# A selective-scan block on one core: the lead ahead of the first scan is put in a new order

## The chip, the cores and the metric

One core of a Trainium2 chip runs the whole program; the other cores are idle. The metric is the device time of one execution in microseconds (us). The kernel before took 762.43 us as the median of 3 runs (761.95 to 764.49).

## The reference

Two batches of 2048 tokens with 256 features. Six vectors per batch (shift, scale and gate of two halves) come from `silu(c) @ wmod`. Cut to what matters:

```
mod = (silu(c) @ wmod).reshape(2, 6, 1, 256)            # sa, ca, ga, sb, cb, gb
ga, gb = sign(g) * max(|g|, 0.25)                        # bounded away from zero
h  = layernorm(x) * (1 + ca) + sa
u  = silu(conv3(layer_norm(h) @ in_proj.T))              # 96 channels
delta = softplus(u @ dt_part ...) * 0.001 ; B, C = parts of u @ x_proj.T
state[t] = exp(delta*A) * state[t-1] + delta*B*u ; y = sum(state * C) + u*D
x  = x + ga * (y @ out_proj.T + h)
h  = layernorm(x) * (1 + cb) + sb
x  = x + gb * (shared expert(h) + routed expert of 8, top 1 (h))
```

## The kernel before, in words

The tokens are 32 tiles of 128. A *unit* i is two tiles, one of each batch (`tiles`), so there are 16 units. The sequence is cut into `NC` = 4 chunks of 512 tokens. Channels (96) of the two batches are packed into 128 + 64 partitions, called X = 0 and X = 1. The scan of one chunk is 24 tiles of 128x512: 16 state indices for X = 0, then 8 for X = 1.

Each engine has its instruction list written out by hand, and semaphores tie the lists together. An engine does its list strictly in order, so a wait holds everything behind it. There are three parts:

1. **The lead**, everything before the first scan. A unit goes: `unit_h` (VectorE: first layer norm with modulation, statistics of the second), `unit_root` (GpSimd: power -0.5), `unit_nm` (VectorE), `unit_z` (ScalarE: normalise), `unit_t` (TensorE: transposes), `unit_zev` (ScalarE), `unit_in` (TensorE: in_proj), `unit_xev` (ScalarE). Units 0 to 4 are needed for the convolution of chunk 0 (`conv(0, X)`, each 3 taps). Then five *items* follow (`item`, `item_out`): the B rows, the C rows, the rank-6 delta rows, and the two delta projections. `split_first`, `split_copy` and `split_second` cut the B rows into bfloat16 parts. `step_size` (ScalarE: Abs, Relu, Exp), `log_in` (VectorE), `logs` (ScalarE: Ln), `step_sum` and `step_u` (VectorE) make the step size and its product with u. `decays` (ScalarE: Exp) makes the decay of a scan tile, `bcast_B` (TensorE) its B rows.
2. **The walks.** `walk(slot, c, n)` runs 24 slots; slot j scans tile j of chunk c (`scan_tile`: multiply L1173, scan L1180), and beside it the projections and step sizes of chunk n and, from chunk 1 on, the feed-forward half of chunk c-1. The first walk (c = 0) also does the remaining units (`unit_of`: one every second slot, from unit `WALK_U` on) and cuts the weights of the shared expert into two bfloat16 parts.
3. **The end**: the last feed-forward tiles and the routed expert.

What in the lead of before the change touches:

- The residual is prepared by GpSimd: `unit_gated(i)` (L527, L530) computes R = R + ga * H for the two tiles of unit i. Only when all four of chunk 0 are through (the counter `r0` reaches 8, L753) may ScalarE start `step_size`, since the step sizes are written into the place of H.
- ga needs the second column block of `wmod` (1 MB, `WM[:, :, CH:3*CH]`, L427), transfer, four products `mods(b, 1..2, bank)`, copies out (L1122 to L1125) and `bound_gate` (L1030 to L1035). The three `woutT` transposes (L1738) and their six copies (L1116) come before.
- GpSimd's list before `gates`: one power over units 0 to 4 (L546), five `unit_root`, then one power over the other 11 units (L546 again), which waits for `rv1`, that is for VectorE's `stats_x(5, 16)` (L985, L989, L991), which stands behind `bound_gate` in VectorE's list. Only then come `unit_gated(0)` and (1), `split_first(0)`, `unit_root(5)`, `unit_gated(2)`, `split_second(0)`, `unit_gated(3)`.
- TensorE waits for all small transfers of the SP queue (`sm`) before the transposes of the in_proj weights (L1486); ScalarE and TensorE wait for all small transfers of ScalarE's queue (`sa`).
- Units 5 and 6 are done in the lead, and `WALK_U` = 7.

Of the kernel before, what the change touches and what calls it, by code (L numbers as in the profile page):

```python
# [41 lines left out]
WALK_U = 7  # L42
# [9 lines left out]
ITEMS = 5  # L52
assert NTILE == 3 * U
# [38 lines left out]
def adaln_block(nc, x, lnw, lnb, inW, convw, convb, xW, dtW, dtb, alog, dpar, outW, rW, guW, dnW,  # L92
                sgW, suW, sdW, cond, wmod, consts, selc, out):
    ctx = ExitStack()
    with ctx:
# [97 lines left out]
        dg = carve(3, 2, P)  # L193
# [16 lines left out]
        def Hflat(t0, n):  # L210
# [16 lines left out]
        names = ("z0 crd xh xr ids hot tk mev gates ex wl ab rt xa xb sm sa cn wm0 wm1 cst sl "  # L227
# [4 lines left out]
                 "oh rk pos smx stn sco hs3 xe rt8 lg8 ht5 htv5 gu5 sg5 a5 at5 atv5 y5 yv5 yb5 ysd0 ysd1").split() + [f"xt{i}" for i in range(NBUF)] + [f"xg{i}" for i in range(NBUF)] + [f"cs{i}" for i in range(NCS)] + "pi pv gg atl htl atl5 htl5 rin0 rin1 gat whi wlo wst0 wst1 wrl".split()  # L232
# [119 lines left out]
        SMALL = {"sm": 0, "sa": 0}  # L352
# [40 lines left out]
        def _(sp):  # L393
            def small(dst, src):
                sp.dma_start(dst, src).then_inc(S["sm"], 16)  # L395
                SMALL["sm"] += 16
# [13 lines left out]
            small(inR[0:DI, 0, :], inW)  # L410
            small(inR[DI:P, 1, :], inW[0:D1A, :])
            small(inR[0:D1B, 2, :], inW[D1A:DI, :])
            small(inR[D1B:P, 2, :], inW[D1A:DI, :])
# [13 lines left out]
            sp.dma_start(WM[:, :, CH:3 * CH], wv[:, :, CH:3 * CH]).then_inc(S["wm1"], 16)  # L427
            sp.dma_start(SELF[0:SR, :], selc).then_inc(S["sl"], 16)
            for b in range(B):
                sp.dma_start(R[:, b * NU + LEAD_U:(b + 1) * NU, :], xv[:, b, LEAD_U:NU]).then_inc(S["xb"], 16)  # L430
# [17 lines left out]
            def rows_c(n):  # L448
                sp.wait_ge(S["pv"], n * ITEMS + 2)
                sp.dma_start(crows[n * B * NS:(n + 1) * B * NS, :], bc[0:B * NS, 1, :]).then_inc(S["crd"], 16)  # L450
# [63 lines left out]
        def _(gp):  # L514
# [18 lines left out]
            def split_first(n):  # L533
                gp.wait_ge(S["pv"], n * ITEMS + 1)
                gp.wait_ge(S["hp"], n + 1)
                nc.gpsimd.tensor_tensor(spl[0:SR, :], bc[0:SR, 0, :], parts(n, SR), ALU.subtract).then_inc(S["sp0"], 1)
# [5 lines left out]
            for g0, g1 in ((0, B * LEAD_U), (B * LEAD_U, NT)):  # L542
                gp.wait_ge(S["rv1"], 1 + (g0 > 0))
                if g0 == 0:
                    gp.wait_ge(S["ax"], 1)
                nc.gpsimd.tensor_tensor(rsx[:, g0:g1], rsx[:, g0:g1], expo[:, g0:g1], ALU.pow).then_inc(S["sq1"], 1)  # L546
                if g0 == 0:
                    for i in range(LEAD_U):
                        unit_root(i)
# [26 lines left out]
            def slot(c, n, j):  # L576
# [74 lines left out]
        def _(act):  # L651
# [1296 lines left out]
```

## Time and profile before

| | |
|---|---|
| median of 3 runs | 762.43 us |
| the profiled execution's own time | 764.13 us |
| its span, first to last instruction | 762.3 us |
| busy: PE / VectorE / ScalarE / GpSimd | 600.8 / 559.7 / 336.7 / 425.7 us |
| mean granted TensorE clock | 0.921 |
| first scan starts | 110.79 us |
| 25th scan (first of the second walk) starts | 205.59 us |

The span is some 2 us shorter than the execution's own time, because the time before the first and behind the last instruction isn't in it. The shares of the page (PE 79% of the span) are means over parts with different limits: the page's 40 slices show PE at 2 to 7 tenths over the first 110 us and at 9 over the last 200.

### The profile page before, as it was taken

To read this page: it belongs to the slowest core of one execution; us is meant where nothing else is said; L and a number is where in the kernel's file an instruction comes from. 1 tells how busy PE (TensorE), PEld (TensorE's weight loads), DVE (VectorE), ACT (ScalarE), POOL (GpSimd) and SP (SyncE) were. 2 spreads that over 40 slices of the span, in tenths; PEclk is the share of its full clock that TensorE was granted. 3 is DMA by queue.
4 is the path that set the end of the run, shared out by engine and by line. 5 is a ranking of instruction groups with operands and counts; after the bars stand their busy time and mean duration, and the time that the engine had idled before them with its cause. 6 is when DMAs were issued, how large, how long until landed. Compare 5 with 4: busy or idle time off the path is not lost.

```text
span 762.3 us, 11063 instructions
## 1 busy us (share of the span) xinstructions
PE 600.8 (79%) x3187; PEld 356.5 (47%) x3232; DVE 559.7 (73%) x1130; ACT 336.7 (44%) x704; POOL 425.7 (56%) x431
## 2 busy tenths in 40 slices
PE   2577046787778768998678879989869999999994
PEld 1443033444333224454344545656546666666662
DVE  4657569897887787888989997756964666666663
ACT  0233345667754556647655347245213333333330
POOL 1103717674589846997566678151017766666622
PEclk9599557999888689999999999999989999999998
DMA  6801102322356644456476545972214222222310
GB/s 164 253 1 40 47 0 83 96 75 92 94 155 205 199 128 139 134 160 195 138 232 195 181 167 183 406 321 84 84 44 136 91 84 87 76 84 89 85 41 9
DMA packets 58157, 96.76 MB, mean 127 GB/s; under 512 B 11976, under 2 KB 29651, under 8 KB 56980
## 3 DMA queue, kind: packets, MB, share of 16 engines
q1 hardware_dynamic: 49540, 81.32, 32.8%
q0 software_dynamic: 5616, 14.43, 6.5%
q10 hardware_dynamic: 2944, 0.30, 0.3%
q8 instruction: 30, 0.49, 0.3%
q14 instruction: 27, 0.22, 0.1%
HBM read 70.58 MB, written 26.35 MB: 127 GB/s over the span
## 4 chain that ended last, share of the span: by engine, by line
PE 48%; DVE 20%; issue 13%; POOL 8%; ACT 5%; DMA 2%; SPq 2%; DVEq 0%; POOLq 0%; ACTq 0%
PE PS L1631 9%; PE PS L1632 8%; PE PS L1630 8%; PE PS L1573 5%; DVE WR L1180 5%; PE PS L1637 3%; DVE PS L1173 3%; POOL WR L566 3%; PE PS L1616 2%; PE PS L1516 2%; PE PS L1564 2%; PE PS L1508 2%; POOL tmp L527 2%; SPq L395 1%; PE PS L1624 1%
## 5 line engine op out<-in xcount | busy, mean ns | idle before, releaser
L566 POOL TENSOR_TENSOR WR<-WR 128x512 f32<-128x512 f32 x96 | 123.8, 1293 | 75.4 <-DVE WR L1180 69.2
L1180 DVE TENSOR_TENSOR_SCAN WR<-WR,PS 128x512 f32<-128x512 f32 x96 | 122.9, 1280 | 15.5 <-issue 5.4
L1573 PE MATMUL PS<-WR,CST 128*128 128x512 f32 x192 | 110.5, 659 | 2.9 <-POOL WR L566 2.6
L797 ACT ACTIVATE WR<-H,WR 128x512 f32<-128x512 f32 x96 | 68.6, 716 | 41.3 <-DVE WR L1180 41.0
L1564 PE MATMUL PS<-WR 96*128 96x512 bf16 x96 | 40.5, 424 | 58.3 <-DVE WR L1180 56.7
L1446 DVE TENSOR_TENSOR av<-sg,PS 128x512 f32<-128x512 f32 x39 | 26.8, 688 | 64.6 <-ACT sg L952 64.6
L612 POOL DMA_INDIRECT H<-xs,idin x39 | 39.5, 1012 | 60.5 <-DVEq L1355 48.9
L629 POOL DMA_INDIRECT out<-yb,idout x39 | 39.3, 1009 | 51.0 <-DVE yb L1460 31.8
L1173 DVE TENSOR_TENSOR PS<-H,PS 128x512 f32<-128x512 f32 x96 | 65.7, 684 | 0.0
L952 ACT ACTIVATE sg<-PS 128x512 f32<-128x512 f32 x39 | 23.3, 597 | 85.6 <-PE PS L1632 85.6
L1631 PE MATMUL PS<-WR,hT 128*128 x156 | 59.4, 381 | 1.2 <-issue 0.2
L1632 PE MATMUL PS<-WR,hT 128*128 x156 | 59.2, 379 | 0.0
L1630 PE MATMUL PS<-WR,hT 128*128 x137 | 51.9, 379 | 0.0
L1564 PEld LDWEIGHTS PS<-WR 96*128 96x128 bf16 x96 | 9.6, 100 | 89.5 <-DVE WR L1180 80.9
L1508 PE MATMUL PS<-av,WR 128*128 128x128 f32 x192 | 31.2, 324 | 21.9 <-ACT av L704 15.7
L1637 PE MATMUL PS<-CST,av 128*128 128x128 f32 x284 | 43.3, 276 | 4.0 <-DVE aT L1426 3.7
L1573 PEld LDWEIGHTS PS<-WR,CST 128*128 128x128 f32 x192 | 39.8, 211 | 12.7 <-POOL WR L566 6.1
L619 POOL DMA_INDIRECT H<-xr,idin x39 | 37.9, 972 | 11.9 <-issue 11.9
L1508 PEld LDWEIGHTS PS<-av,WR 128*128 128x128 f32 x192 | 29.0, 233 | 32.1 <-ACT av L704 25.8
L1630 PE MATMUL PS<-WR,aT 128*128 x156 | 42.5, 273 | 1.1 <-DVE yb L1457 1.1
L1637 PEld LDWEIGHTS PS<-CST,av 128*128 128x128 f32 x284 | 35.0, 142 | 16.7 <-DVE av L1420 4.6
L1631 PE MATMUL PS<-WR,aT 128*128 x156 | 42.5, 273 | 0.0
(259 smaller groups left out, 1539.4 us busy)
## 6 DMA issues: line engine op xcount, KB each, us to landing
WR<-crows SPq DMA_DIRECT2D x64, 192.0 KB, 3.3
WR<-wsp SPq DMA_DIRECT2D x8, 1536.0 KB, 14.2
WR<-crows SPq DMA_DIRECT2D x64, 128.0 KB, 3.2
WR<-in_L_ffn_gate_up_proj SPq DMA_DIRECT2D x32, 256.0 KB, 3.3
wsp<-yb SPq DMA_DIRECT2D x24, 256.0 KB, 2.0
wsp<-WR SPq DMA_DIRECT2D x24, 256.0 KB, 2.1
WR<-crows SPq DMA_DIRECT2D x64, 64.0 KB, 3.5
WR<-in_L_ffn_down_proj SPq DMA_DIRECT2D x16, 256.0 KB, 3.0
```

The source lines that it names most:

```text
L566: nc.gpsimd.tensor_tensor(g[:, k % 2, :], hs[:, k % NH, :], cs[:, k % NCS, :], ALU.mult).then_inc(S["g"], 1)
L612: gp.indirect_dma_start(out=H[:, t % NBUF, :], out_offset=None, in_=xs[:, :], in_offset=bass.IndirectOffsetOnAxis(ap=idin[:, t:t + 1], axi ...
L797: nc.scalar.activation(dA[:, k % 2, :], dl(c, X), ACT.Exp, scale=Apar[:, i:i + 1]) \
L1173: ch.link(V.tensor_tensor(PS[:, i % 2, :], ww(c, X), PS[:, i % 2, :], ALU.mult))
L1180: V.tensor_tensor_scan(hs[:, k % NH, :], dA[:, k % 2, :], PS[:, i % 2, :], state[:, i:i + 1], ALU.mult, ALU.add).then_inc(S["sc"], 1)
L1508: last = T.matmul(PS[:, 7, X * P:(X + 1) * P], winT[:, m, k, :], zT[:, i % 2, b, k, :], start=(j == 0), stop=(j == n - 1))
L1564: T.matmul(PS[:, i % 2, :], sel[0:SR, i, :], parts(c, SR), start=True, stop=True) \
L1573: T.matmul(PS[:, 3, :], ident, g[:, (c * NTILE + i) % 2, :], start=(i in (0, NA)), stop=(i in (NA - 1, NTILE - 1))).then_inc(S["y"], 1)
L1630: T.matmul(o, lhs[:, 0, k, :], wh(k), start=(k == 0), stop=False)
L1631: T.matmul(o, lhs[:, 0, k, :], wl(k), start=False, stop=False)
L1632: last = T.matmul(o, lhs[:, 1, k, :], wh(k), start=False, stop=(k == n - 1))
L1637: last = T.transpose(PS[:, 6, k * P:(k + 1) * P], av[:, p, k * P:(k + 1) * P], ident)
```

## The change

On all five lists, with no change to what is computed:

- SP queue: the second part of `wmod` goes to ScalarE's queue, directly behind the out_proj rows. The other rows of x come as unit 5 first (`xb`), then the selection matrix, then units 6 to 15 (`xc`). The in_proj rows have a semaphore of their own (`s1`), and so have the tap and parameter rows of ScalarE's queue (`s2`).
- TensorE: `mods(b, 1)` stand before the bias products; `mods(b, 2)` stand behind the items of chunk 0. The `woutT` transposes go to slots 1 and 3 of the first walk. Item order is now delta rows, B, delta projection 0, C, delta projection 1. Unit 6 leaves the lead.
- VectorE: `unit_h(0)` before the copies of `winT`; fewer, wider copies; statistics in three groups (units 0 to 4, unit 5, units 6 to 15); the ga copies and `bound_gate` directly behind unit 4; `bound_gate` in 4 instead of 6 instructions; the bound of gb in slot 5 of the first walk; `step_sum` and `step_u` of X = 1 in its slots 1 and 2.
- GpSimd: the tap diagonals `dg` (one 128x768 multiply in place of VectorE's six); `unit_gated(0..3)` ahead of the split; the third power behind it; `woutT` times ga (`scale_out`) in slot 5.
- ScalarE: `step_size` in three pieces; for chunk 0 Abs and Exp come before the wait for `r0`, and each X has its own wait.
- First walk: ten units (`WALK_U` = 6), the items, splits and conversions two or so slots later.

```diff
-WALK_U = 7
+WALK_U = 6
+GROUPS = ((0, LEAD_U), (LEAD_U, WALK_U), (WALK_U, NU))
+STEP_X1, BOUND_GB, SCALE_OUT = 1, 5, 5
+OUT_T, OUT_ROWS = (1, 3), 10
-SILU, ABS, LOG_IN, LOG, STEP, STEP_U = 1, 16, 17, 18, 19, 20
-CONV_AT = {0: (7, 8), 1: (17, 20), 2: (17, 20)}
-ITEM_AT = {0: (10, 11, 12, 13, 14), 1: (2, 5, 8, 11, 14), 2: (2, 5, 8, 11, 14)}
-SPLIT_AT = {0: 12, 1: 4, 2: 4}
-ROWS_C_AT = {0: 14, 1: 12, 2: 12}
+ABS, LOG_IN, LOG, STEP, STEP_U = ({0: a, 1: b, 2: b} for a, b in ((18, 16), (19, 17), (20, 18), (21, 19), (21, 20)))
+CONV_AT = {0: (9, 10), 1: (17, 20), 2: (17, 20)}
+CONV_NEXT = {0: (19, 22), 1: (17, 20)}
+ITEM_AT = {0: (12, 13, 14, 15, 16), 1: (2, 5, 8, 11, 14), 2: (2, 5, 8, 11, 14)}
+SPLIT_AT = {0: 15, 1: 7, 2: 7}
+ROWS_C_AT = {0: 17, 1: 13, 2: 13}
...
# GpSimd
-            for g0, g1 in ((0, B * LEAD_U), (B * LEAD_U, NT)):
-                gp.wait_ge(S["rv1"], 1 + (g0 > 0))
...
+            roots_x(0)
+            for i in range(LEAD_U):
+                unit_root(i)
+            gp.wait_ge(S["s2"], 16 * TAP_DMAS)
+            nc.gpsimd.tensor_tensor(dg, ident.unsqueeze(1)...
+            roots_x(1)
             gp.wait_ge(S["gates"], 1)
             unit_gated(0)
             unit_gated(1)
-            split_first(0)
             unit_root(LEAD_U)
             unit_gated(2)
+            unit_gated(3)
+            split_first(0)
             split_second(0)
-            unit_gated(3)
-            unit_root(LEAD_U + 1)
+            roots_x(2)
...
# ScalarE
+            def step_max(n, X):
+                act.wait_ge(S["r0"], U * n + U // 2 * (X + 1))
+                act.wait_ge(S["z1"], U * n + U // 2 * (X + 1))
+                nc.scalar.activation(dl(n, X), vz[:, X, :], ACT.Relu).then_inc(S["mx"], 1)
...
-            item_out(0, 0, 0)
-            item_out(0, 1, 1)
-            item_out(0, 2, 3)
+            item_out(0, I_DT, 5)
+            item_out(0, I_B, 3)
+            item_out(0, I_D0, 0)
+            step_abs(0, 0)
+            step_exp(0, 0)
             split_copy(0)
-            item_out(0, 3, 5)
-            item_out(0, 4, 0)
+            item_out(0, I_C, 5)
+            item_out(0, I_D1, 1)
+            step_abs(0, 1)
+            step_exp(0, 1)
             unit_z(5)
-            step_size(0)
+            step_max(0, 0)
+            step_log(0, 0)
+            step_max(0, 1)
+            step_log(0, 1)
             unit_zev(5)
+            decays(0, 0)
             unit_xev(5)
-            logs(0)
...
# VectorE, behind unit_nm(4)
-            v.wait_ge(S["sa"], SMALL["sa"])
-            for k in range(3):
-                for X in range(2):
-                    ch.inc(V.tensor_scalar(dg[:, k, X, :], ident, par[:, X, k:k + 1], None, ALU.mult))
...
+            v.wait_ge(S["xb"], 16 * B)
+            stats_x(*GROUPS[1])
             v.wait_ge(S["mev"], 1)
+            mods_out(1, 0, 1)
             bound_gate(MODA[:, :, GA, :])
             v.sem_inc(S["gates"], 1)
+            unit_h(5)
...
# TensorE
             pe.wait_ge(S["e0"], 1)
+            pe.wait_ge(S["wm1"], 16)
+            mods(0, 1, 0)
+            mods(1, 1, 1).then_inc(S["mev"], 1)
+            pe.wait_ge(S["sm"], SMALL["sm"])
...
+            item(0, I_DT, 5)
+            item(0, I_B, 3)
+            pe.wait_ge(S["e1"], 2)
+            item(0, I_D0, 0)
+            item(0, I_C, 5)
+            item(0, I_D1, 1)
+            pe.wait_ge(S["pv"], I_D0 + 1)
+            mods(0, 2, 3)
+            mods(1, 2, 0).then_inc(S["mev"], 1)
             unit_t(5)
             unit_in(5)
...
+            bcast_B(0, 0)
             pe.wait_ge(S["pv"], ITEMS)
-            bcast_B(0, 0)
             bcast_B(0, 1)
-            unit_t(6)
-            unit_in(6)
             walk(slot, 0, 1)
```

## Rows read from the trace of the kernel before

**Rows 1.** Busy time by stretch: stretch, length, busy time of each engine, PEclk, DMA share, GB/s.
```profile
0.00:110.80 110.80, 52.28 (x198) 32.05 (x199) 66.33 (x220) 33.41 (x59) 27.28 (x31) 0.78 0.30 87
110.80:205.60 94.80, 71.97 (x258) 37.76 (x257) 84.30 (x154) 59.88 (x128) 57.92 (x58) 0.88 0.27 83
205.60:762.30 556.70, 476.58 (x2734) 286.73 (x2778) 409.04 (x758) 243.38 (x519) 340.45 (x343) 0.96 0.44 142
```

**Rows 2.** Chain that ended last, in order of time: start, length, what.
```profile
44.48 25.01 issue
69.53 5.28 POOL WR L546
...
90.76 1.15 ACT WR L756 x2
...
110.79 1.28 DVE WR L1180
```

**Rows 3.** Timeline of the start: start, length, engine, line, what; last the wait.
```profile
10.37 5.61 PE L1474 MATMUL PS<-H,WR 128*128 128x512 f32 x8 [10.37 <-DMA H<-in_L_wmod]
16.33 0.48 SPq L427 DMA_DIRECT2D H<-in_L_wmod  x1
...
20.66 1.11 PE L1486 MATMUL PS<-CST,H 128*128 128x128 f32 x6 [4.68 <-DMA H<-in_L_attn_x_proj_W]
...
23.32 0.87 DVE L1001 SCALAR_TENSOR_TENSOR H<-R,WR,PS 128x256 f32<-128x256 f32 x2 [0.16 <-DVE WR L1076]
...
26.13 0.70 POOL L521 TENSOR_TENSOR rs<-rs,expo 128x2 f32<-128x2 f32 x1 [10.89 <-DVE rs L1018]
```

**Rows 4.** DMA issues: what, queue, count, KB each, median us to landing.
```profile
R<-in_L_attn_feat_patch SPq DMA_DIRECT2D x2, 1408.0 KB, 16.2
...
H<-in_L_wmod SPq DMA_DIRECT2D x1, 1024.0 KB, 6.5
```

**Rows 5.** Timeline, units 1 to 3 of the lead.
```profile
33.27 0.57 ACT L704 ACTIVATE av<-PS 128x512 f32<-128x512 f32 x1
...
39.03 1.58 PE L1508 MATMUL PS<-av,WR 128*128 128x128 f32 x12 [1.29 <-ACT WR L712]
...
40.45 0.60 PE L1496 MATMUL PS<-CST,sg 128*128 128x128 f32 x4
...
49.95 0.62 ACT L712 ACTIVATE WR<-PS,WR 128x128 f32<-128x128 f32 x2
```

**Rows 6.** Timeline of PE: convolution, items, and the transposes of unit 5.
```profile
59.83 5.39 PE L1516 MATMUL PS<-WR 128*128 128x512 f32 x12 [0.81 <-ACT WR L712]
66.09 5.46 PE L1526 MATMUL PS<-WR 128*96 128x512 f32 x12 [0.87 <-ACT WR L719]
72.23 1.98 PE L1529 MATMUL PS<-WR 12*128 12x512 f32 x4 [0.68 <-ACT WR L740]
...
95.94 2.93 PE L1508 MATMUL PS<-av,WR 128*128 128x128 f32 x12 [9.33 <-ACT av L704]
```

**Rows 7.** Timeline of the lead's second half, all engines.
```profile
57.67 0.42 DVE L1031 TENSOR_SCALAR aT<-WR 128x512 f32<-128x512 f32 x1
...
76.13 1.40 POOL L530 TENSOR_TENSOR R<-R,tmp 128x256 f32<-128x256 f32 x2
...
77.90 0.95 DVE L1031 TENSOR_SCALAR aT<-MODB 128x512 f32<-128x512 f32 x1
...
84.36 1.08 ACT L696 ACTIVATE sg<-H,nm,rs 128x256 f32<-128x256 f32 x2
...
99.55 1.28 ACT L766 ACT_TABLE_LOAD   x1
...
100.84 1.15 ACT L766 ACTIVATE WR<-WR 128x512 f32<-128x512 f32 x2
```

**Rows 8.** DVE's groups in 110.8 to 205.6: count, busy, mean ns, idle before.
```profile
L1180 DVE TENSOR_TENSOR_SCAN WR<-WR,PS 128x512 f32<-128x512 f32 x25 | 32.0, 1280 | 12.3 <-issue 5.4 <-ACT WR L797 4.5 <-DVE PS L1173 1.6
L1173 DVE TENSOR_TENSOR PS<-H,PS 128x512 f32<-128x512 f32 x24 | 16.4, 685 | 0.0
```

More of the change, by code:

```diff
@@ L426, in _ @@
             small(xR[RK:2 * RK, 2, 1, 0:D1B], xW[0:RK, D1A:DI])
[L427 to L430, printed above, removed]
+            for i0, i1, which in ((LEAD_U, WALK_U, "xb"), (WALK_U, NU, "xc")):
+                for b in range(B):
+                    sp.dma_start(R[:, b * NU + i0:b * NU + i1, :], xv[:, b, i0:i1]).then_inc(S[which], 16)
+                if which == "xb":
+                    sp.dma_start(SELF[0:SR, :], selc).then_inc(S["sl"], 16)
             def fetch(n):
@@ L582, in slot @@
                     unit_gated(i)
+                if c == 0 and j == SCALE_OUT:
+                    scale_out()
                 if n is not None and j == SPLIT_AT[c]:
@@ L993, in unit_h @@
             def unit_h(i):
[L995 to L998 removed]
+                if i == OUT_ROWS:
+                    v.wait_ge(S["wo"], 2)
+                for m in range(3):
+                    if i == GROUPS[m][0]:
+                        v.wait_ge(S["sq1"], m + 1)
                 n0 = ch.n
@@ L1058, in pro_slot, with step_sum @@
-            def pro_slot(c, n, j):
-                if j == LOG_IN:
-                    log_in(n)
-                if j == STEP:
-                    step_sum(n)
-                if j == STEP_U:
-                    step_u(n)
+            def step_sum(n, X):
+                v.wait_ge(S["mx"], n * 2 + X + 1)
+                v.wait_ge(S["sp"], n * 2 + X + 1)
+                ch.link(V.tensor_tensor(dl(n, X), dl(n, X), cv[:, X, :], ALU.add))
+                V.tensor_tensor(dl(n, X), dl(n, X), et[:, X, :], ALU.subtract).then_inc(S["dlt"], 1)
@@ new lines, in step_u, with pro_slot @@
+            def step_u(n, X):
+                v.wait_ge(S["dlt"], n * 2 + X + 1)
+                v.wait_ge(S["u"], n * 2 + X + 1)
+                ch.link(V.scalar_tensor_tensor(ww(n, X), dl(n, X), 0.001, uu(n, X), ALU.mult, ALU.mult))
+            def pro_slot(c, n, j):
+                if j == LOG_IN[c]:
+                    log_in(n)
+                for X in range(2):
+                    if j == STEP[c]:
+                        step_sum(n, X)
+                    if j == STEP_U[c]:
+                        step_u(n, X)
+                if c == 0 and j == STEP_X1:
+                    step_sum(0, 1)
+                if c == 0 and j == STEP_X1 + 1:
+                    step_u(0, 1)
+                if c == 0 and j == BOUND_GB:
+                    bound_gate(MODB[:, :, GB - 3, :])
@@ L1144, in _ @@
             log_in(0)
-            unit_h(6)
-            step_sum(0)
-            step_u(0)
-            unit_nm(6)
+            v.wait_ge(S["mev"], 2)
+            mods_out(2, 3, 0)
+            step_sum(0, 0)
+            step_u(0, 0)
             def aggregate(which, rvs):
@@ L1687, in ffn_slot, with out_transposes @@
                             lambda k: wdn(WSl, k, batch(u)), (S["atl"], q + u + 1)).then_inc(S["y3"], 1)
+            def out_transposes(ms):
+                for m in ms:
+                    for k in range(KD):
+                        last = T.transpose(PS[:, 5, ((m % 2) * KD + k) * P:((m % 2) * KD + k + 1) * P], outR[:, k, m, :], ident)
+                last.then_inc(S["wo"], 1)
             def slot(c, n, j):
@@ L1715, in _ @@
             last.then_inc(S["w0"], 1)
+            unit_t(0)
             for m, n in ((0, SR), (1, SR)):
```

268 lines of the change are left out of this document (121 added, 147 removed).

## The prediction

> **What bounds the kernel now.** I read the busy time by stretch first. The first 110.8 us hold no scan, and no engine is busy for more than 66 of them (VectorE 66.33, PE 52.28) [rows 1]; so this stretch is bound by order, not by work. In the second stretch, the first walk, VectorE is busy 84.30 of 94.8 us [rows 1]: near a bound. Then I read the chain of waits for the lead. Its largest piece is 25.01 us of "issue" from 44.48 on, and behind it GpSimd's power of 5.28 us [rows 2]. The timeline shows that the power waits for VectorE's statistics, which stand in VectorE's list behind the out-projection copies, the modulation copies and the gate. GpSimd, idle for 25 us, then does four gated units of 2.8 us each (L530's half is 1.40 [rows 7]) and the split, and only at 90.76 does ScalarE start the step sizes [rows 2]. The first scan starts at 110.79 [rows 2]. The remaining 556.7 us [rows 1] have the same work in both kernels.
>
> **The new lead, step by step (times from the span's start).**
>
> *Start.* The first modulation products end at 15.98 [rows 3]. The in_proj transposes were held until 20.66 by transfers of x_proj rows [rows 3]; with a semaphore of their own they run at 16.0 to 17.1. VectorE scales PSUM to 16.8, does `unit_h(0)`, 2.7 us (from 23.32 to the root that it releases at 26.13 it is 2.81, of which 0.1 is the hand-over [rows 3]), and two wide PSUM copies, estimated 1.1: 20.7.
>
> *Second modulation column.* Eight products took 5.61 us from a cold start [rows 3], so 20.7 to 26.4. Its transfer landed after 6.5 us [rows 4]. It is now issued near 9.2 (an estimate: 4.2, where ScalarE begins, and nine issues of some 0.55) instead of 16.33 [rows 3]: landed by 16, not late. The parameter rows behind it on ScalarE's queue move back by one issue, 0.5, and z(0) at 21 comes behind the last of them. Then 12 bias products, 1.6 if their clock is that of the 12 at 39.03 [rows 5]: 28.0. VectorE's scaling of the weights, 0.9: 28.9. Meanwhile TensorE does `unit_t(0)` and ten small transposes, 2.0: `unit_in(0)` starts at 30.0.
>
> *Units 1 to 4.* Each round is ScalarE's two evacuations 0.57 + 0.62, TensorE's 1.58 + 0.60 [rows 5], plus 0.15 for hand-overs: 3.5. VectorE's round (2.7 + root 0.70 [rows 3] + 0.2 = 3.6, but begun 6 us earlier) and ScalarE's 1.08 of `unit_z` [rows 7] lie beside it. So `unit_in(4)` ends at 45.7 and the convolution starts at 46.4, against 59.83 [rows 6]: 13.4 earlier. What hides the taps now made on GpSimd: its list is empty at 37, a 128x768 multiply at the 1.40 per 512 elements of L530 is 2.1 us; done by 40, with 6 us to spare. If that cover were gone it would cost its 2.1.
>
> *Gate and gated rows.* VectorE goes from the weights at 28.9 through h(3) 2.8, the small copies 1.3 (33.1), h(4) and its root and mean term 3.9: 37.1. Statistics of one unit 1.3, copies 1.4, four gate instructions 2.3: gates at 42.1. GpSimd: 4 x 2.8 + root 0.7: all gated by 54.2 (58 if VectorE's tensor_scalar and two-input instructions collide with it: L1031 took 0.95 beside GpSimd against 0.42 without it [rows 7]). ScalarE needs the first two units at 65.0 and all four at 67.4. So the wait for `r0` is gone, and what is late next is TensorE and ScalarE. VectorE's h(5), selection copy and ten units of statistics (2.7 + 1.8 + 8.3, partly waiting for GpSimd's root at 48.5) end near 58, ahead of `log_in` at 62.6.
>
> *Convolution to first scan.* From convolution to item was 66.09 - 59.83 = 6.26 [rows 6]: items start at 52.7. Delta rows and B, 1.82 each (5.46 / 3), end at 56.3; delta projection 0, 0.99 (1.98 / 2) [rows 6], at 57.3. ScalarE: B out twice 57.5, projection out 58.2, Abs 58.7, table load and Exp (1.28 + 0.64 [rows 7]) 60.7, split copy 61.4, C and projection 1 out 62.7, Abs and Exp 63.9, z(5) 65.0, Relu 65.5, table load and Ln 67.4, Relu and Ln of X = 1 68.6, zev(5) 69.2, table load and the first decay 71.2. Beside it: GpSimd's split 57.7 to 58.8 and 61.5 to 62.6; VectorE `log_in` to 65.2, modulation copies, `step_sum(0,0)` 67.5 to 68.9. TensorE: `mods(b, 2)` 60.1 to 63.7 hidden; unit_in(5) from 69.3; TensorE has been idle since 65.7, so I take the slow 2.93 [rows 6] and not 1.58: 72.2; B rows 0.6, multiply 0.7: first scan at 73.7. Saved in the lead: 110.8 - 73.7 = 37.1 us.
>
> From the load at 99.55 to the activation at 100.84 the row shows 1.29 us [rows 7], and so I count each load. The Trainium skill, "ScalarE: Activation LUTs", What ACT_TABLE_LOAD costs, puts a drain of about 1.38 us behind each 1283 ns load; by that page the three loads from convolution to scan would add 4.1 and the sum would be 738.
>
> **The first walk gets longer.** VectorE is what it waits for, idle only 12.3 us ahead of scans [rows 8]. Added to it: one more unit 2.7 + 0.2 for its mean term, `step_sum` and `step_u` of X = 1 2.1, the bound of gb 2.2: together 7.2, all in slots that VectorE fills without gaps. The last two and the `step_sum` lie beside GpSimd's gated units and `scale_out`; by the ratio 0.95 / 0.42 [rows 7] they could double, which I take a third of: 1.5. The out-projection transposes and their two ScalarE copies (1.0) lie beside VectorE's slots. Bounds of the whole: 3 (if half is taken up by the 12.3 of idle time) to 18 (everything added, doubled, with ScalarE's 1.0 and a late conv in slot 22). I take 8.7.
>
> **Walks 2 to 4.** The items keep slots 2, 5, ..., 14 with two roles exchanged; the split moves from slot 4 to 7, which has the same place in the cycle of three. Same work: 0, bounds -2 to +2.
>
> **Sum.** Own time of the profiled execution 764.13 - 37.1 + 8.7 = 735.7. The profiled execution is 1.7 above the median 762.43; scaled to the median 734.0.
>
> **Rivals.**
>
> 1. *The first walk takes back more.* ScalarE (59.88 busy) and TensorE (71.97 in 94.8 at a mean clock of 0.88 [rows 1]) have their convolutions and step sizes squeezed into the last six slots, and VectorE collides with GpSimd. For it: the first walk already has 12.3 us of gaps [rows 8] with the old spacing. Against: these gaps move with the work, not grow. Walk +18: 743.5. Chance 0.17.
> 2. *Transfers late.* If the 1 MB now issued among the first loads of x and constants lands as slowly as the x rows did (16.2 us [rows 4]), it comes at 25.4 and not by 20.7: +4.7, 739. It stands ahead of everything on TensorE. For it: it now shares the DMA engines with those loads. Against: 6.5 us is what it took when 2.8 MB of x followed right behind it. Chance 0.13.
> 3. *Another wait holds the scan, the change doesn't do what it says.* The gated rows were not what set the end of the lead but for example the C rows spread from memory. Against: `crows` are needed only by the product behind a scan, and are issued near 62. Then 762. Chance 0.03.
> 4. *Slower: the clock.* The granted clock was 0.78 in the lead and 0.88 in the walk [rows 1]. If TensorE stayed at 1.2 GHz through the first walk (it starts it after an idle lead), its 71.97 us of work would become 71.97 x 0.88 / 0.5 = 127, and with it the walk, instead of 94.8: +32, against -37.1: -5. It turns slower once the low clock also lasts 10 us or more into the second walk, which loses some 0.5 us in each; with 20 such us, 767. Against: the mean of 0.88 says that in the walk of before the clock was high for three quarters of it, after a lead with more idle time. Chance 0.03.
> 5. *Each table load costs double.* If ScalarE stood still once more for the length of each of the three loads between convolution and scan, 3 x 1.28 = 3.8: 738. Chance 0.03: the activation at 100.84 follows the load at 99.55 at once [rows 7]. This is the drain that the Trainium skill, "ScalarE: Activation LUTs", describes.
>
> **How the numbers follow.** Forecast 0.61, own range 728 to 740; rivals as above. Range for 8 in 10: below, walk +3 and downstream -2 and a lead at the fast clock (-1.3): 725; above, rival 1 and 2: 744. What a measurement can tell from no change is about 0.3%, 2.3 us. Faster: forecast and rivals 1, 2, 5, 0.94; same 0.03; slower 0.03.
>
> **What would show it.** Right: in the timeline the convolution (L1516's successor) starts at 45 to 48; the gate's last instruction ends at 41 to 44; no GpSimd wait of over 6 us between the roots and the gated rows; first scan at 72 to 77; 24 scans later at 174 to 180; the rest 555 to 559 us long. Wrong: a TensorE wait for `wmod` behind 21 us (rival 2); scans of the first walk with more than 15 us of gaps (rival 1); a first decay that waits for anything but ScalarE's own list; the stretch behind the second walk's start more than 3 us longer (then the new item order costs something I put at nothing).

## The result, and the profile after

The kernel with the change took 738.35 us (median of 4, 738.08 to 738.64) against 762.43: a ratio of 0.9679 [0.9661, 0.9697], 24.1 us faster. The forecast was 734.0 in a range of 725 to 744. The sign, the size and the order of the steps came out; one term of the sum was too small, by more than the bounds I had given it.

The profiled execution of after took 738.08 with a span of 736.3. Busy time by the same stretches as [rows 1] (stretch, length, busy time and instructions of PE, PEld, DVE, ACT, POOL, then PEclk, DMA share, GB/s), cut at the first scan and at the 25th, with which the second walk begins:

```profile
0.00:73.60 73.60, 46.97 (x178) 25.84 (x178) 50.59 (x172) 32.54 (x57) 26.69 (x32) 0.91 0.46 131
73.60:176.30 102.70, 73.81 (x272) 40.06 (x273) 93.43 (x171) 60.47 (x129) 63.98 (x62) 0.85 0.25 77
176.30:736.30 560.00, 483.74 (x2738) 288.19 (x2781) 409.27 (x758) 244.08 (x520) 340.07 (x343) 0.94 0.44 142
```

The lead went from 110.8 to 73.6 (-37.2), the first walk from 94.8 to 102.7 (+7.9), and the rest from 556.7 to 560.0 (+3.3): -26.0, which is 764.13 - 738.08. On TensorE, ScalarE and GpSimd little less is done in the lead (PE 52.28 to 46.97, ScalarE 33.41 to 32.54, GpSimd 27.28 to 26.69). VectorE does 15.7 us less in it (66.33 to 50.59), of which the first walk gets 9.1 back. The larger part of the 37.2 is holes: the time in which VectorE stood still in the lead fell from 44.5 to 23.0, TensorE's from 58.5 to 26.6. The granted clock of the lead also rose, from 0.78 to 0.91; what that alone gave is not separated.

The lead of after on TensorE, from its timeline (start, length, engine, line, what; last the wait), and under it two rows of GpSimd's and six of the stretch ahead of the first scan:

```profile
10.41 6.58 PE L1511 MATMUL PS<-H,WR 128*128 128x512 f32 x8 [10.41 <-DMA H<-in_L_wmod]
16.82 0.82 PE L1523 MATMUL PS<-CST,H 128*128 128x128 f32 x6
21.60 6.12 PE L1511 MATMUL PS<-H,WR 128*128 128x512 f32 x8 [3.96 <-DVEq L1138]
30.46 1.60 PE L1545 MATMUL PS<-av,WR 128*128 128x128 f32 x12
41.46 1.58 PE L1545 MATMUL PS<-av,WR 128*128 128x128 f32 x12 [2.34 <-ACT WR L736]
47.15 5.39 PE L1553 MATMUL PS<-WR 128*128 128x512 f32 x12 [0.81 <-ACT WR L736]
53.31 3.77 PE L1563 MATMUL PS<-WR 128*12 128x512 f32 x8 [0.78 <-ACT WR L743]
69.38 2.93 PE L1545 MATMUL PS<-av,WR 128*128 128x128 f32 x12 [3.33 <-ACT av L728]
...
44.09 1.42 POOL L536 TENSOR_TENSOR tmp<-H,WR 128x256 f32<-128x256 f32 x2 [3.04 <-DVEq L1169]
63.11 3.53 POOL L554 TENSOR_TENSOR WR<-WR,expo 128x20 f32<-128x20 f32 x1
...
58.90 0.63 ACT L778 ACTIVATE WR<-WR 128x512 f32<-128x512 f32 x1
59.54 1.28 ACT L787 ACT_TABLE_LOAD   x1
60.84 0.63 ACT L787 ACTIVATE WR<-WR 128x512 f32<-128x512 f32 x1
69.34 1.28 ACT L834 ACT_TABLE_LOAD   x1
70.64 0.72 ACT L834 ACTIVATE WR<-H,WR 128x512 f32<-128x512 f32 x1
73.57 1.28 DVE L1217 TENSOR_TENSOR_SCAN WR<-WR,PS 128x512 f32<-128x512 f32 x1
```

What to see: the second column's products do not wait for their transfer (the wait at 21.60 is for VectorE), so rival 2 is out. The 25 us of idle GpSimd between roots and gated rows [rows 2] is gone, since its gated rows now begin at 44.09. Both table loads shown are followed by their activation 1.30 us after they began, and the one at 59.54 also begins as soon as the activation ahead of it ends (58.90 + 0.63), so rival 5 is out. The Trainium skill, "ScalarE: Activation LUTs", What ACT_TABLE_LOAD costs, adds a drain of about 1.38 us to each load; these rows have no room for it on either side of a load, and the measurement decides. And the 2.93 at 69.38, unit 5's in_proj after an idle TensorE, is where I took it from [rows 6].

The first walk of after, VectorE's groups, against [rows 8]:

```profile
L1217 DVE TENSOR_TENSOR_SCAN WR<-WR,PS 128x512 f32<-128x512 f32 x25 | 32.0, 1280 | 6.0 <-issue 4.6 <-DVE PS L1210 0.6
L1210 DVE TENSOR_TENSOR PS<-H,PS 128x512 f32<-128x512 f32 x24 | 16.5, 688 | 0.0
```

The idle time ahead of scans fell from 12.3 to 6.0, and with that rival 1 is out, as it wanted more than 15: VectorE does 9.1 us more (84.30 to 93.43) and the walk takes 7.9 more.

### The profile page after: what moved, and what is told of

The parts are those of the page before. It is cut to its first block, busy times and chain, and to the rows that moved or that the text cites. A ratio compares the mean times of both kernels' runs of the same rounds, so it can differ in the third digit from the quotient of the medians.

```text
span 736.3 us, 11045 instructions
## 1 busy us (share of the span) xinstructions
PE 604.5 (82%) x3187; PEld 354.1 (48%) x3232; DVE 553.3 (75%) x1099; ACT 337.1 (46%) x706; POOL 430.7 (59%) x436
## 4 chain that ended last, share of the span: by engine, by line
PE 53%; DVE 24%; issue 10%; ACT 6%; POOL 4%; DMA 2%; SPq 0%; DVEq 0%; POOLq 0%; ACTq 0%
PE PS L1668 9%; PE PS L1669 9%; PE PS L1667 8%; PE PS L1610 6%; DVE WR L1217 6%; DVE PS L1210 4%; PE PS L1674 3%; PE PS L1553 2%; POOL WR L585 2%; PE PS L1511 2%; PE PS L1601 2%; PE PS L1545 2%; PE PS L1653 2%; PE PS L1563 1%; PE PS L1661 1%
## 5 line engine op out<-in xcount | busy, mean ns | idle before, releaser
L585 POOL TENSOR_TENSOR WR<-WR 128x512 f32<-128x512 f32 x96 | 125.5, 1310 | 70.4 <-DVE WR L1217 67.4
L1610 PE MATMUL PS<-WR,CST 128*128 128x512 f32 x192 | 113.1, 673 | 2.9 <-POOL WR L585 2.9
L1667 PE MATMUL PS<-WR,aT 128*128 x156 | 42.5, 273 | 1.1 <-DVE yb L1494 1.1
L1668 PE MATMUL PS<-WR,aT 128*128 x156 | 42.5, 273 | 0.0
L1669 PE MATMUL PS<-WR,aT 128*128 x156 | 42.5, 273 | 0.0
L616 POOL TENSOR_TENSOR yb<-WR,yb 128x512 bf16<-128x512 f32 x24 | 26.9, 1121 | 20.1 <-ACT yb L908 19.4
```

The costliest lines, as they stand in the source:

```text
L585: nc.gpsimd.tensor_tensor(g[:, k % 2, :], hs[:, k % NH, :], cs[:, k % NCS, :], ALU.mult).then_inc(S["g"], 1)
L1610: T.matmul(PS[:, 3, :], ident, g[:, (c * NTILE + i) % 2, :], start=(i in (0, NA)), stop=(i in (NA - 1, NTILE - 1))).then_inc(S["y"], 1)
L1667: T.matmul(o, lhs[:, 0, k, :], wh(k), start=(k == 0), stop=False)
L1668: T.matmul(o, lhs[:, 0, k, :], wl(k), start=False, stop=False)
L1669: last = T.matmul(o, lhs[:, 1, k, :], wh(k), start=False, stop=(k == n - 1))
```

## The experiments

Two tables serve all of them. The first is read from the traces, in us: start of the first scan; from it to the first scan of the second walk (walk 1); the second walk (walk 2) and in it the time from its first scan to its second (slot 0); from the first scan of the third walk to the end (later); and the length of the first eight modulation products, which are the same instructions in every kernel and differ only by the clock that the execution was granted.

```
                      first   walk 1  walk 2  slot 0  1+2     later   first eight
before                110.79   94.80   89.92   4.27   184.72  466.79  5.61
after                  73.57  102.70   93.43   5.98   196.13  466.60  6.58
after_again            72.37  102.54   93.73   6.11   196.27  466.76  6.04
conv_slot21            70.91  104.31   92.15   4.42   196.46  466.63  5.39
old_items              72.21  103.92   91.01   5.97   194.93  466.56  5.82
taps_early             72.45  102.55   94.69   6.51   197.24  466.41  6.48
powers_first           84.75  103.88   91.46   6.38   195.34  466.71  6.32
powers_last_alone     107.19   93.57   91.57   5.34   185.14  466.77  5.75
mods_in_gaps           72.81  103.83   92.07   5.97   195.90  466.59  6.04
steps_after_residual   72.62  102.56   93.80   6.16   196.36  466.52  6.17
no_gb_bound            75.13  100.90   94.24   6.43   195.14  467.93  5.18
unit6_in_idle          72.38  102.63   93.83   7.80   196.46  466.46  6.03
warm_before_scan       70.27  102.55   94.68   6.51   197.23  466.50  5.32
unit6_taps_order       71.06  103.84   92.51   8.63   196.35  463.79  5.08
```

The second is the times: median, lowest to highest, ratio to the kernel before on the same chip.

```
conv_slot21           736.46  733.50 to 738.25  0.9650 [0.9603, 0.9696]
old_items             735.60  733.75 to 735.94  0.9635 [0.9596, 0.9673]
powers_first          751.70  748.63 to 751.78  0.9852 [0.9815, 0.9889]
taps_early            739.33  735.64 to 741.29  0.9688 [0.9637, 0.9740]
powers_last_alone     758.50  756.57 to 762.85  0.9933 [0.9895, 0.9970]
mods_in_gaps          738.59  737.10 to 739.96  0.9672 [0.9633, 0.9711]
no_gb_bound           737.32  733.96 to 740.08  0.9635 [0.9590, 0.9679]
steps_after_residual  739.09  737.35 to 741.95  0.9685 [0.9643, 0.9727]
after_again           737.46  735.79 to 741.45  0.9656 [0.9631, 0.9682]
unit6_in_idle         737.17  737.06 to 737.42  0.9644 [0.9624, 0.9665]
warm_before_scan      736.54  735.80 to 737.25  0.9638 [0.9618, 0.9659]
unit6_taps_order      735.72  733.06 to 737.96  0.9633 [0.9611, 0.9654]
```

The runs were made on three chips: the first four of this table on one (the kernel before at 763.76 there), the next four on a second (763.65), the last four on a third (764.41). So a comparison of one of the first eight with after_again crosses chips. The executions of one program scatter by up to some 6 us here (after_again 735.8 to 741.5), so medians that differ by 2 or 3 us are not told apart, and the stages decide. Two traces of one program differ in "1+2" by 0.14 and in "first" by 1.2.

### The order on GpSimd, taken back: powers_first

```diff
-gp.wait_ge(S["gates"], 1); unit_gated(0); unit_gated(1)
-unit_root(5); unit_gated(2); unit_gated(3); split...; roots_x(2)
+unit_root(5); roots_x(2)
+gp.wait_ge(S["gates"], 1); unit_gated(0..3); split...
```

> The changed kernel with GpSimd's list as before in one respect: unit 5's root and the power over units 6 to 15 stand ahead of the four gated units. Theory (GpSimd's order is a large part of the gain): VectorE's statistics are done at 56.8, power to 60.4, four gated units of 2.9 to 72, split copy 73.8 instead of 61.4, so first scan near 86 instead of 73.6, and time 750.5. Rival (the gain is in the early gate alone and the lists have slack for this): first scan below 77, time below 742.

First scan 84.75 against 72.37 in after_again, and 751.7 us. GpSimd's timeline:

```profile
46.05 2.13 POOL L530 TENSOR_TENSOR rs<-rs,expo 128x2 f32<-128x2 f32 x1 [5.88 <-DVE rs L1065]
56.55 3.52 POOL L554 TENSOR_TENSOR WR<-WR,expo 128x20 f32<-128x20 f32 x1 [8.36 <-DVE WR L1037]
60.03 1.41 POOL L536 TENSOR_TENSOR tmp<-H,WR 128x256 f32<-128x256 f32 x2
```

The power waits 8.36 us for statistics that VectorE reaches late, and the gated rows start at 60.03 and not 44. Of the 37.2 us of the lead, 11.2 (against after) to 12.4 (against after_again) hang on this order. With every other edit of the lead in place and only this one taken back, the first scan is still 26.0 earlier than in before; which of those edits give it is not shown, as no run has the early gate, or the in_proj rows' own semaphore, by itself. Rival 3, by which the gated rows did not set the end of the lead, is out with this run.

### The same order without the early gate: powers_last_alone

The kernel before, with only the power over units 5 to 15 put behind the first two gated units.

```diff
-roots_x(0); roots; roots_x(1)          # power of units 5 to 15 ahead
-gp.wait_ge(S["gates"], 1); unit_gated(0); unit_gated(1)
+roots_x(0); roots
+gp.wait_ge(S["gates"], 1); unit_gated(0); unit_gated(1); roots_x(1)
```

> The kernel before with one part of the change: GpSimd's power over units 5 to 15 stands behind the first two gated units and not ahead of the first. The gate stays at 60.3. Theory (the gain comes from gate and list together, so the list alone gives little): gated units 0 and 1 run from 60.5 to 66.2 in the time in which GpSimd waited for the statistics; the power from 69.5 to 74.8 as before; then only two gated units are left, so the residual is complete near 85.2 and not 90.7, first scan at 105.5, time 757. Rival (the order of GpSimd's list is the whole story): first scan under 95, time under 747.

First scan 107.19, 3.6 earlier; ratio 0.9933. In GpSimd's timeline the gated rows wait 16.6 us for the gate, since the gate itself is late:

```profile
60.69 1.41 POOL L527 TENSOR_TENSOR tmp<-H,WR 128x256 f32<-128x256 f32 x2 [16.63 <-DVEq L1131]
...
69.81 5.23 POOL L545 TENSOR_TENSOR WR<-WR,expo 128x22 f32<-128x22 f32 x1 [3.47 <-DVE WR L993]
```

So the order is worth 3.6 when it is the only edit, and 11 to 12 when it comes last. The other edits are worth 26.0 without it. The two parts give 29.6 and the whole 37.2 to 38.4: some 8 us appear only when both are there. That it is the early gate with which the order works together is a reading of the 16.63 us of wait, not shown by itself.

### The second column in the gaps: mods_in_gaps

In after its eight products stand ahead of everything on TensorE; here they stand in two halves in the gaps behind units 1 and 2.

```diff
-mods(0, 1, 0); mods(1, 1, 1)     # ahead of the bias products
 unit_t(2)
+mods(0, 1, 0)
 unit_in(2); unit_t(3)
+mods(1, 1, 1)
```

> The changed kernel with the second modulation column's products taken from the place ahead of the bias products and put into TensorE's gaps behind units 2's and 3's transposes. In the changed kernel they take 6.12 us from 21.60, with everything of TensorE behind them. Theory A (they are the path): unit 0's in_proj starts some 5 us earlier, first scan at 69, time 734. Theory B (VectorE is right behind, and these products are what brings the clock up): VectorE's bias copies come behind its third unit anyway, in_proj of unit 0 starts at 29 but takes 2.9 instead of 1.6, the gate comes 3 us later; first scan between 72.5 and 75, time 737.5 to 740.

```profile
21.32 2.02 PE L1761 MATMUL PS<-WR 128*128 128x1 f32 x12 [4.16 <-DMA H<-in_L_attn_x_proj_W]
...
28.62 2.93 PE L1545 MATMUL PS<-av,WR 128*128 128x128 f32 x12 [2.54 <-DVEq L1149]
...
35.55 1.88 PE L1511 MATMUL PS<-H,WR 128*128 128x512 f32 x4
37.27 1.50 PE L1545 MATMUL PS<-av,WR 128*128 128x128 f32 x12
39.04 1.88 PE L1511 MATMUL PS<-H,WR 128*128 128x512 f32 x4
```

The products themselves went from 5.40 (after_again) to 2 x 1.88 and off the path, but the first scan came at 72.81, against 72.37. Unit 0's in_proj starts at 28.62 and not 29.25 as in after_again, only 0.6 earlier, and takes 2.93 instead of 1.60; the convolution starts at 46.38 against 45.94. Two things took the gain. TensorE got to unit 0 early but waited 2.54 us for VectorE (the wait at 28.62). And the granted clock from 21 to 31 us was 0.55, in after_again 0.83; in this kernel TensorE had only short products in that stretch, where after_again has the eight long ones. The net cost of the eight on the path, which I had as 5.7, is near nothing.

### Where the first walk's end comes from: unit6_in_idle, conv_slot21, no_gb_bound

First, one unit of VectorE's work (2.9 us) out of the walk and into an idle stretch of the lead:

```diff
 step_u(0, 0)
+unit_h(6)                # in the lead; its other steps in slots 0 to 2
-WALK_U = 6
+WALK_U = 7
```

> The changed kernel with unit 6's first pass on VectorE (unit_h, 2.7 us) moved out of the first walk into VectorE's idle time between the first step product (ends at 70.05) and the first B rows (72.84); the rest of unit 6 goes into slots 0 to 2, all later units one pair of slots earlier. Theory (a unit in the first walk costs VectorE's full 2.9, since VectorE bounds it): first scan unchanged, first walk 99.8 instead of 102.7, time 735.5. Rival (the first walk also waits for ScalarE and TensorE, which are given nothing less to do): walk 102 or more, time 738.

If VectorE sets the walk's length, as my sum has it, it ends 2.9 earlier. It did not: 102.63 against 102.54. VectorE's busy time did fall, from 93.39 to 90.91; the time came back as waits. Three rows of VectorE in unit6_in_idle:

```profile
153.70 0.43 DVE L1087 TENSOR_SCALAR WR<-WR 128x512 f32<-128x512 f32 x1 [0.75 <-ACT WR L788]
163.79 0.69 DVE L1094 TENSOR_TENSOR H<-H,WR 128x512 f32<-128x512 f32 x1 [2.51 <-ACT WR L800]
181.42 0.75 DVE L1205 SCALAR_TENSOR_TENSOR WR<-WR,PS 128x512 f32<-128x512 f32 x1 [5.13 <-PE PS L1614]
```

and the answering ones of after_again:

```profile
163.69 0.69 DVE L1093 TENSOR_TENSOR H<-H,WR 128x512 f32<-128x512 f32 x1 [0.65 <-ACT WR L799]
179.63 0.75 DVE L1203 SCALAR_TENSOR_TENSOR WR<-WR,PS 128x512 f32<-128x512 f32 x1 [3.45 <-PE PS L1610]
```

VectorE arrives 1.8 us earlier at the step sizes of the next chunk and waits 1.9 us longer for ScalarE's Ln, which starts when it did before. ScalarE in turn waited for TensorE. This is its timeline in unit6_in_idle, and behind it TensorE's:

```profile
161.06 0.69 ACT L748 ACTIVATE WR<-PS,WR 128x512 f32<-128x512 f32 x1 [3.57 <-PE PS L1557]
161.76 1.28 ACT L800 ACT_TABLE_LOAD   x1
163.06 1.15 ACT L800 ACTIVATE WR<-WR 128x512 f32<-128x512 f32 x2
...
158.28 2.74 PE L1557 MATMUL PS<-WR 128*128 128x512 f32 x6
...
172.02 0.59 PE L1605 MATMUL PS<-WR 96*128 96x512 bf16 x1 [8.85 <-DVE WR L1219]
172.41 1.91 PE L1614 MATMUL PS<-WR,CST 128*128 128x512 f32 x2
174.11 3.56 PE L1557 MATMUL PS<-WR 128*128 128x512 f32 x6
```

The chain is half of the next convolution (158.28), its evacuation, a table load, Ln, VectorE. So the step sizes near the end of the first walk are set by TensorE's and ScalarE's order, and VectorE has slack there. Behind it the freed TensorE stood idle for 8.85 us, and its next products and convolution half took 1.91 and 3.56 instead of 1.02 and 2.74: slot 0 of walk 2 grew from 6.11 to 7.80.

conv_slot21 moves that second convolution half one slot earlier:

```diff
-CONV_NEXT = {0: (19, 22), 1: (17, 20)}
+CONV_NEXT = {0: (19, 21), 1: (17, 20)}
```

> The changed kernel with one number changed: the second convolution of chunk 2 goes in slot 21 of the first walk and not 22. In the changed kernel the second walk's first slot is 5.98 us long (4.27 before): TensorE waits until 179.57 for the last low part of the shared weights, which GpSimd makes behind ScalarE's high part, which stands in ScalarE's list behind the evacuation of that convolution. Theory (the late convolution holds the weight piece): that slot comes back to 4.3, walk 1 and 2 together 1.7 us shorter, whole time 736.6. Rival (the weight piece is late because VectorE's gate multiplication of it is late): slot length stays near 6.0, time within 0.3 of 738.3.

Slot 0 fell from 5.98 to 4.42, nearly the 4.27 of before, and walk 1 grew by 1.6: their sum 108.73 against 108.68. The piece costs the same on either side of the boundary. In the last slot of walk 1 VectorE now waits for that half: the slot grew from 2.50 to 4.26. The theory held in its first step, that the late half holds up slot 0, and fell in its second, that moving it gains time. Why the half finds no cover on either side is not shown.

no_gb_bound leaves out the bound on gb, one of the items I had added to the walk (the kernel then doesn't compute that bound):

```diff
-if c == 0 and j == BOUND_GB: bound_gate(...)
```

> The changed kernel without the bound of gb (gb is used as it comes); the four instructions are in slot 5 of the first walk. Slot 5 to 6 takes 6.72 us there against 4.99 before. Theory (VectorE fills the first walk, so all that is put on it is paid): the first walk gets 2.2 to 3 us shorter, 102.7 to 100, time 735.6. Rival (later gaps of the walk take it up): first walk 102 or more, time 738.

Walk 1 became 1.6 to 1.8 shorter: of the slot's 4.5 us (6.71 to 2.19), 2.2 came back two slots later, and more towards the end. "1+2" fell by 1.0 to 1.1. VectorE's busy time in the walk fell by 3.9 (93.4 to 89.5), since beside GpSimd's work in that slot the bound's four instructions take about twice the 2.2 I had for them. So the walk gets back less than half of what the bound costs VectorE. In this trace the later part is 1.2 longer (467.93), so the whole from the first scan on is not shorter. Its lead came later (75.13) for a reason of its own, read below.

### The item order, taken back: old_items

```diff
+order(n) = (B, C, DT, D0, D1) for n >= 2, as before; C rows and split moved along
-SPLIT_AT = {0: 15, 1: 7, 2: 7};  ROWS_C_AT = {0: 17, 1: 13, 2: 13}
+SPLIT_AT = {0: 15, 1: 4, 2: 4};  ROWS_C_AT = {0: 17, 1: 12, 2: 12}
```

> The changed kernel with the item order of before (B, C, delta rows, projections) and the split in slot 4 for the chunks prepared in the second and third walk. The stretch from the 25th scan to the end was 556.7 before and is 560.0 now; 1.7 of the 3.3 stands in the first slot of the second walk, the rest between slots 9 and 17. Theory (the new order and place of the split, through a GpSimd that is late with the product at slot 10 and a TensorE clock that falls there): 558.2 for the stretch, time 736.6. Rival (the 1.8 is a shift of the clock's low stretches that comes with any new timing, not with the order): the stretch lands anywhere from 558 to 562 and the low clock stretch is in another place, time 738 to 740.

Walk 2 is 2.4 to 2.7 shorter than in the two traces of after, walk 1 is 1.2 to 1.4 longer; "1+2" falls by 1.2 to 1.3. That is more than the 0.14 between the two traces of one program, but mods_in_gaps, which doesn't touch the items, shows the same exchange between the walks (103.83 and 92.07, together 0.2 to 0.4 less than the two of after). So at most about 1 us of the excess belongs to the order of items, and one trace doesn't prove it.

### Three small steps of the lead: taps_early, steps_after_residual, warm_before_scan

taps_early puts the 128x768 multiply for the taps ahead of unit 4's root:

```diff
-for i in range(5): unit_root(i)
-dg = ident * taps
+for i in range(4): unit_root(i)
+dg = ident * taps
+unit_root(4)
```

> The changed kernel with the tap diagonals (one 128x768 multiply on GpSimd) made ahead of unit 4's root instead of behind it. In the changed kernel unit 4's mean term took 1.43 us instead of 0.16, exactly while that multiply ran (37.70 to 39.17), and unit 3's in_proj round took 4.36 us instead of 3.30. Theory (VectorE was locked out of a port by the multiply, and the loss is on the path): the mean term is back at 0.16, the convolution starts 1.1 earlier, first scan at 72.5, time 737.2. Rival (the multiply beside unit 4's passes only moves the collision, or VectorE's delay had cover): first scan at 73.4 to 75, time 738 to 739.5.

It was tried because of two lines of after, GpSimd's multiply and VectorE's mean term of unit 4, from the timeline:

```profile
37.70 1.47 POOL L561 TENSOR_TENSOR WR<-CST,WR 128x768 f32<-128x768 f32 x1
37.77 1.43 DVE L1070 SCALAR_TENSOR_TENSOR nm<-mv,rs 128x2 f32<-128x2 f32 x1 [0.81 <-POOL rs L530]
```

128 x 2 elements took 1.43 us; the same instruction took 0.15 at 158.46 in after_again. It ended when GpSimd's instruction ended. In taps_early the mean term of unit 4 is back at 0.16. The first scan came at 72.45, 1.1 earlier than in after, and 0.08 later than in after_again, whose first eight products had been 0.44 shorter. "1+2" grew by 1.0. No gain in the time.

steps_after_residual takes back the split of the step sizes (absolute value and exponential between the items), as before the change:

```diff
-step_abs(0, 0); step_exp(0, 0)     # behind D0, likewise behind D1
+step_size(0)                       # whole, behind unit_z(5), waiting for r0
```

> The changed kernel with ScalarE's step sizes as before: Abs, Relu and Exp of both X in one piece behind unit 5's normalisation and the wait for all four gated units, then both Ln. Prediction's theory (the split into pieces is part of the gain, since ScalarE's list is the path from the items on): Exp comes 5 us later, first scan at 76, time 741. Rival (with the gated units done at 57.6 the wait is empty, and ScalarE does the same instructions in another order with the same number of table loads): first scan within 1.2 of 73.6, time 737 to 739.5.

First scan 72.62 against 72.37, where the prediction's own theory had it 2.4 later: that split was worth nothing that shows. Unit 5's in_proj starts 1.3 earlier (66.86, in after_again 68.18), but the first decay 1.7 later (71.16 against 69.44): one wait takes the place of the other.

warm_before_scan adds idle products on TensorE in its gap ahead of unit 5 (four calls, eight products in the trace):

```diff
 unit_t(5)
+pe.wait_ge(S["pv"], I_C + 1)
+for k in range(4): T.matmul(PS[:, 5, :], ident, CST[:, 0:CH])   # result unused
 unit_in(5)
```

> The changed kernel with four more products of 128x512 (into a free bank, the result is used by nothing) in TensorE's idle time ahead of unit 5's in_proj (66.1 to 69.4). Theory (the clock falls in that idle time, and the slow 2.93 of unit 5 stands on the path): unit 5's in_proj takes 1.6 and the first two B rows 0.6 together, first scan 1.4 to 1.9 earlier than in the changed kernel on this chip; the walk, bound by VectorE, as long as before; time 1.5 less. Rival (ScalarE's decay at 71.4 and VectorE hold it anyway): less than 0.8 earlier.

```profile
64.11 3.60 PE L1807 MATMUL PS<-CST 128*128 128x512 f32 x8
67.61 1.60 PE L1545 MATMUL PS<-av,WR 128*128 128x128 f32 x12
69.05 0.60 PE L1601 MATMUL PS<-WR 96*128 96x512 bf16 x2
```

Unit 5's in_proj took 1.60 and not 2.93, and the product behind it 0.60 and not 1.06; the first scan came at 70.27, 2.1 earlier than in after_again, of which 0.6 is its start. The walks gave it back ("1+2" 197.23 against 196.27), and 736.54 against 737.46 is not resolved.

### The same kernel again, and three edits together

after_again is the kernel with the change once more, on the chip of the last three runs.

> The changed kernel itself once more, beside the next three on one chip. It gives how much one and the same program moves: the runs of this study differ by up to 3 us in when TensorE's clock rises under the first modulation products (5.2 to 6.6 us for the same eight). Expected: 738 to 739, single executions between 735.5 and 741, first scan 71 to 75.

The median was 737.46 (735.79 to 741.45) and the first scan came at 72.37; the median is 0.5 below what I expected, and one execution 0.4 above the 741 named for it.

unit6_taps_order joins unit6_in_idle, taps_early and old_items.

> Three of the edits together on the changed kernel: unit 6's first pass in the idle time, the taps ahead of unit 4's root, the old item order for chunks 2 and 3. Theory (their gains of 2.9, 1.1 and 1.8 are in different places and add up): 732.5. Rival (the gain of the item order was the clock's phase, and the taps' gain is lost again later, as in the run of the taps alone): 735 to 736.

735.72 against 737.46: the lowest median but one, with intervals of the ratio that overlap (0.9611 to 0.9654, 0.9631 to 0.9682). In its trace the later part is 3.0 shorter (463.79); its three edits show nothing of the kind in their own traces (466.41 to 466.56), so this stays open. It beats the kernel before; that it beats the changed one is not shown.

## Why the prediction was right, and where it was off

1. *Start.* The two sets of eight products had other sizes: 6.58 and 6.12 us, where I had 5.61 and 5.7, as the clock rose late in that execution. Unit 0's in_proj started at 30.46 (forecast 30.0). Transfer: on time.
2. *Units 1 to 4.* 3.3 us per round rather than 3.5, but one round was 4.4 (2.34 us of wait at 41.46, behind the slowed mean term of unit 4). I had given the multiply for the taps as hidden by an idle GpSimd; it was, on GpSimd, and its cost appeared on VectorE. Convolution at 47.15, forecast 46.4, between the 45 and 48 I had named.
3. *Gate and gated rows.* The gates ended near 44.0, forecast 42.1, at the edge of the 41 to 44 named; all gated by 57.6, which lies between the 54.2 and the 58 with collisions. At 46.96 one GpSimd pair took 2.87 instead of 1.42 beside a VectorE cast of 1.75:

```profile
46.82 1.75 DVE L1172 CAST WR<-WR 96x3072 bf16<-96x3072 f32 x1
46.96 2.87 POOL L536 TENSOR_TENSOR tmp<-H,WR 128x256 f32<-128x256 f32 x2
```

The Trainium skill, "SBUF — State Buffer", Who interferes with whom, says of such a cast, in the mode that takes the port pair shared with GpSimd, that whichever of the two issues first keeps the pair for its whole instruction. These rows agree: the pair's delay of 1.45 is about the 1.6 that was left of the cast. It was not late: ScalarE needs them after 64.
4. *Convolution to first scan.* Items at 53.31 (52.7), table loads 1.30 each, in_proj 2.93: 20.3 from the items to the scan, forecast 21.0. First scan 73.57, forecast 73.7. The agreement to 0.1 is partly luck: late by 0.7 at the convolution and early by as much behind it; after_again had 72.37.
5. *First walk.* +7.9, forecast +8.7. The sum held, the reason only in part. I charged each added piece to VectorE in full. VectorE's added work is indeed 9.1, but taking 2.9 of it out again changed nothing (unit6_in_idle), and taking out the bound gave 1.6 to 1.8. So that the sum came within 0.8 is in part luck, and what makes up the 7.9 is not fully shown. By the starts of the scans, the walk of after is only 0.9 behind that of before at the end of slot 20; slot 21, into which the change puts `STEP` and `STEP_U` of the next chunk (slots 19 and 20 before), takes 8.90 instead of 1.91, and slots 22 and 23 are equal. In the last slots the walk follows a chain TensorE, ScalarE, VectorE. That squeeze of convolutions and step sizes into the last six slots is what I had put in rival 1, at a chance of 0.17 and with a price of 18; the place was right, the price wrong.
6. *Walks 2 to 4: the term that failed.* I put 0, bounds -2 to +2, because the work is the same; it was +3.3. That is also more than the 3 us that I had named as a sign of being wrong. All of it is in walk 2 (89.92 to 93.43); from the third walk on, the kernels take 466.79 and 466.60. Of the 3.5, 1.7 stands in slot 0. There VectorE waits for a product of TensorE, which waits for the last low part of the shared weights (`WSl`, GpSimd), which waits for its high part (`WSh`, ScalarE), and this now stands behind the evacuation of the second half of a convolution. The rows of after:

```profile
174.36 2.74 PE L1553 MATMUL PS<-WR 128*128 128x512 f32 x6
177.14 0.69 ACT L747 ACTIVATE WR<-PS,WR 128x512 f32<-128x512 f32 x1 [3.09 <-PE PS L1553]
177.72 0.62 ACT L908 ACTIVATE WSh<-WR 128x512 bf16<-128x512 f32 x1
...
179.57 0.39 PE L1601 MATMUL PS<-WR 96*128 96x512 bf16 x1 [1.39 <-POOL WSl L616]
```

and of before, where the high part is made at 205.04, ahead of the walk's first scan:

```profile
197.54 2.74 PE L1516 MATMUL PS<-WR 128*128 128x512 f32 x6
...
207.18 0.39 PE L1564 MATMUL PS<-WR 96*128 96x512 bf16 x1 [1.51 <-POOL WSl L595]
```

In after the half starts 1.9 us ahead of the second walk's first scan at 176.27, in before 8.1 ahead of the one at 205.59. The product behind `WSl` starts 3.3 after that scan in after and 1.6 in before, which is the 1.7. conv_slot21 showed that moving it only moves the cost. The other 1.8 is not settled: the item order, which I had named as the suspect, accounts for at most about 1, and mods_in_gaps, which has the lists of after in this walk, took 1.4 less than after (and 1.1 more in walk 1).

The whole: own time 735.7 forecast and 738.08 measured, +2.4, from -0.1 (lead), -0.8 (walk) and +3.3 (rest). The other 2.0 of the 4.35 between 734.0 and 738.35 is the scaling: the profiled execution of before stood 1.7 above its median, that of after 0.3 below.

The slower rival did not come near: the granted clock in the first walk was 0.85, against 0.88 before.

## What to carry to other kernels

When an early stage is bound by order, find the engine that idles in front of a late wait, and the engine whose list hides the releaser. What one reordering gives depends on the others: the same one gave 3.6 us alone and 11 to 12 on top of the rest. Work pushed out of such a stage into a nearly full one costs time there (7.9 us for 9.1 of VectorE's here), but not piece by piece: one piece of 2.9 cost nothing, so test whose time it is before you optimise it. The busiest engine can have slack exactly where the stage ends. And a stage's boundary moves cost about: read two neighbouring stages as one sum before calling either a gain.

## What the runs showed of the hardware that I had not expected

The same eight products at the start, the first that TensorE does, took 5.08 to 6.58 us in fourteen traces, so a lead that begins on TensorE carries up to 1.5 us that no edit explains. Later in the lead it can be more. In no_gb_bound, whose program is the same up to there, the granted clock fell after a 2.34 us wait that left it at full speed in after. Busy time by stretch of no_gb_bound, 42 to 48 us:

```profile
42.00:48.00 6.00, 3.98 (x14) 3.23 (x15) 4.40 (x10) 4.41 (x8) 5.82 (x7) 0.50 0.01 3
```

and of after:

```profile
42.00:48.00 6.00, 3.90 (x28) 3.13 (x27) 5.74 (x14) 4.22 (x8) 3.83 (x5) 1.00 0.00 0
```

At 0.50, which is 1.2 GHz, unit 4's in_proj took 2.90 instead of 1.58 and the convolution 7.48 instead of 5.39; that made 3.4 us of its late first scan. Any comparison of two leads by one trace each has this noise in it.

The other was the price of small instructions: VectorE's 128x2 mean term took 1.43 us beside one GpSimd multiply, and GpSimd's root of 128x2 2.13 us in powers_first at 46.05, beside the same VectorE cast of 1.75, where it takes 0.70 elsewhere [rows 3]. In both the small instruction was held for about what was left of the long one. Not every pair collides: at 44.09 in after GpSimd's gated rows took their 1.42 beside VectorE's first pass over unit 5.
